# Four attention layers on one core: where TensorE issues the small stages of the multi-head layers, and how the softmax denominators reach the query rows

**Profile.** The page is one execution under the profiler, slowest core; times in us unless marked ns, Lnnn a source line. Parts: engine busy times, 40 slices in busy tenths (PEclk is TensorE's granted clock), DMA queues, the critical chain, the costliest instruction groups (busy, mean ns, idle before and its releaser), DMA issues. The chain is left out here.

```text
span 5185.6 us, 90841 instructions
## 1 busy us (share of the span) xinstructions
PE 4921.5 (95%) x36096; PEld 1985.6 (38%) x36096; DVE 4089.4 (79%) x5804; ACT 3334.6 (64%) x4562; POOL 531.1 (10%) x970
## 2 busy tenths in 40 slices
PE   4999999999999999999999999999699999999998
PEld 1223233322322323232332233222366666666665
DVE  4999998999999999999999999997355555555554
ACT  0777877777777777777777777878344444444443
POOL 3010001001001101100110110000110111011000
PEclk9999999999999999999999999999899999999999
DMA  3001000100100100010010001000000000000001
GB/s 69 1 1 29 2 1 15 15 1 8 22 1 1 22 8 1 12 18 2 1 24 6 2 15 15 1 2 1 7 1 1 1 1 1 1 1 1 1 1 37
DMA packets 49164, 45.64 MB, mean 9 GB/s; under 512 B 13410, under 2 KB 43364, under 8 KB 48740
## 3 DMA queue, kind: packets, MB, share of 16 engines
q1 hardware_dynamic: 48740, 39.83, 4.5%
HBM read 6.17 MB, written 4.72 MB: 2 GB/s over the span
## 5 line engine op out<-in xcount | busy, mean ns | idle before, releaser
L460 ACT ACTIVATE probs<-S 128x768 f32<-128x768 f32 x3456 | 2668.1, 810 | 818.1 <-PE S L702 798.8
L497 DVE TENSOR_REDUCE max_part<-M 128x2 f32<-128x1024 f32 (+1 forms) x1862 | 2266.1, 1217 | 198.0 <-PE M L665 194.5
L712 PE MATMUL O<-probs,v 128*32 128x384 f32 x13824 | 1475.4, 499 | 0.6 <-ACT probs L460 0.5
L665 PE MATMUL M<-ks,qs 48*128 48x512 f16 (+1 forms) x5760 | 1279.4, 366 | 107.7 <-DVE max_part L497 72.9
L507 DVE TENSOR_REDUCE max_part<-M 128x1 f32<-128x512 f32 (+1 forms) x1460 | 993.8, 681 | 51.7 <-PE M L665 51.7
L702 PE MATMUL S<-qs,ks 50*128 50x384 f16 x6912 | 988.6, 327 | 2.6 <-ACT probs L460 2.3
L665 PEld LDWEIGHTS M<-ks,qs 48*128 48x128 f16 x5760 | 320.6, 93 | 1472.8 <-DVE max_part L497 942.0
L1119 DVE TENSOR_REDUCE mxp<-S 128x2 f32<-128x1024 f32 (+1 forms) x432 | 400.4, 955 | 442.8 <-PE S L1281 432.5
L1300 PE MATMUL O<-prT,va 128*128 128x384 f32 x1728 | 685.7, 487 | 0.0
L1073 ACT COPY prT<-Tb 128x384 f32<-128x384 f32 x432 | 206.6, 478 | 603.4 <-PE Tb L1289 603.4
L702 PEld LDWEIGHTS S<-qs,ks 50*128 50x128 f16 x6912 | 347.0, 94 | 376.7 <-ACT probs L460 269.7
(11 more groups left out here) (130 smaller groups left out, 2039.8 us busy)
## 6 DMA issues: line engine op xcount, KB each, us to landing
ks<-k_part SPq DMA_DIRECT2D x192, 72.0 KB, 2.6
qs<-q_part SPq DMA_DIRECT2D x192, 72.0 KB, 2.7
qs<-neg_rows SPq DMA_DIRECT2D x384, 1.5 KB
out_dram<-X SPq DMA_DIRECT2D x4, 1152.0 KB, 10.2
wqkv<-in_L_conv_Wqkv_dram SPq DMA_DIRECT2D x1, 192.0 KB
wqkv<-in_L_conv_w_qkv_dram SPq DMA_DIRECT2D x1, 192.0 KB
wo<-in_L_conv_Wo_dram SPq DMA_DIRECT2D x8, 8.0 KB
wo<-in_L_conv_w_out_dram SPq DMA_DIRECT2D x8, 8.0 KB
```

The lines of the kernel that those rows point to most:

```text
L460: nc.scalar.activation(probs[:, kt % 2, 2 * hp:2 * hp + 2, :], S[:, 2 * hp:2 * hp + 2, 0:QC], ACT.Exp, scale=UNLIFT).then_inc(exp_done, 1)
L497: nc.vector.tensor_reduce(out, of, axis=AX.X, op=ALU.max).then_inc(a_done, 1)
L665: yield nc.tensor.matmul(M[:, bank, w * keys:(w + 1) * keys], qs[rows, r % 2, g, qc, pair, t * P:(t + 1) * P], ks[rows, r % 2, 2 * g + pai ...
L712: mm = nc.tensor.matmul(O[j * HCOL:(j + 1) * HCOL, 0:QC], v[:, r % 2, kt, g * HG + j, :], probs[:, kt % 2, j, :], start=(kt == 0), stop=(k ...
```

**Old kernel.**

- median of 3 runs: 5190.75 us (5186.3 to 5190.78)
- profiled execution: 5187.36 us, its span 5185.6 us
- granted TensorE clock: 0.994 of full speed, that is the 2.4 GHz level
- busy, whole span: PE 95%, DVE 79%, ACT 64%, POOL 10%
- multi-head stretch (200 to 3700 us): of 3500 us PE 3358.43, DVE 3157.00, ACT 2658.28 busy
- weighted sums L712: 13824 matmuls, 1475.4 us busy
- whole-unit reductions L497: 1862, 1217 ns each
- half-unit reductions L507: 1460, 681 ns each

**Computes.**

```python
# x: (4, 48, 48, 128); L = 2304 tokens per image; float32 throughout
def mha(x, Wqkv, bqkv, Wo, bo):                 # layers 0 and 1; layer 1 on a layer norm of x
    q, k, v = split(x @ Wqkv + bqkv)            # 8 heads of 16
    attn = softmax(q @ k.T / sqrt(16), axis=-1) # per head, 2304 x 2304
    return x + (attn @ v).reshape(B, L, C) @ Wo + bo
# layers 2 and 3: group norm, attention with one head of 128, projection, residual
x = layer3(layer2(layer1(layer0(x))))
```

**Change tried.** TensorE now issues both score pairs of a step first, then the first other piece (a small stage or a half unit), then the weighted sum, and then what is left of the row. Before, a small stage stood between the two score pairs, and a second whole unit in front of the weighted sum. The order of the pieces on the other engines is the same. The denominators are brought over by three 128 x 128 transposes of `o_sb` in place of three products with the selector `den_sel`, which goes, and the reciprocal picks column 16 of each 32.

```diff
--- before.py
+++ after.py
@@ -176,7 +176,6 @@
         bits = sb("bits", [P, LAYERS, 2], I32)
         head_scale = sb("head_scale", [P, LAYERS, 2], F32)
         head_bias = sb("head_bias", [P, LAYERS, 2], F32)
-        den_sel = sb("den_sel", [P, HG], F32)
 
         stats = sb("stats", [P, T, 6], F32)
         mean_var = sb("mean_var", [P, T, 2], F32)
@@ -256,7 +255,7 @@
         y_ready = sem("y_ready")
         x_updated = sem("x_updated")
 
-        N_CONST = 9
+        N_CONST = 7
         N_SQUARES = 2
         STACKS = 2 * 2 * BLOCKS
         POOL_MAX_LINKS = 3
@@ -372,13 +371,10 @@
             constant(nc.gpsimd.memset(cols[:, :, 2:3], 1.0))
             constant(nc.gpsimd.memset(v[:, :, :, :, DH:], 1.0))
             constant(nc.gpsimd.memset(ks[:], ROW_UNIT))
-            constant(nc.gpsimd.memset(den_sel[:], 0.0))
             constant(nc.gpsimd.memset(zeros[:], 0.0))
             nc.gpsimd.memset(row_unit[:, 0, :], ROW_UNIT)
             constant(nc.gpsimd.memset(row_unit[:, 1, :], 1.0 / ROW_UNIT))
 
-            constant(nc.gpsimd.affine_select(out=den_sel[:], in_=den_sel[:], compare_op=ALU.not_equal, fill=1.0,
-                                             base=-DH, pattern=[[-HCOL, HG]], channel_multiplier=1))
             pool.wait_ge(w_loaded, 16 * N_WEIGHT_DMAS)
             nc.gpsimd.tensor_tensor(w_square, wqkv[:, :, 0:2 * C], wqkv[:, :, 0:2 * C], ALU.mult).then_inc(squares_set, 1)
             nc.gpsimd.tensor_tensor(col_square[:], cols[:], cols[:], ALU.mult).then_inc(squares_set, 1)
@@ -516,7 +512,7 @@
 
             def invert(n):
                 dve.wait_ge(den_ready, n + 1)
-                nc.vector.reciprocal(den_inv[:], Z[:, 0:COMBOS]).then_inc(inv_ready, 1)
+                nc.vector.reciprocal(den_inv[:].rearrange("p (t j) -> p t j", j=HG), Z[:, 0:QC].rearrange("p (t j r) -> p t j r", j=HG, r=HCOL)[:, :, :, DH]).then_inc(inv_ready, 1)
 
             def normalise(n):
                 dve.wait_ge(wide_ready, n + 1)
@@ -717,7 +713,7 @@
                 pe.wait_ge(*bank2_free(("den", n)))
                 pe.wait_ge(o_copied, n + 1)
                 for t in range(QT):
-                    mm = nc.tensor.matmul(Z[:, t * HG:(t + 1) * HG], o_sb[:, t * P:(t + 1) * P], den_sel[:], start=True, stop=True)
+                    mm = nc.tensor.transpose(Z[:, t * P:(t + 1) * P], o_sb[:, t * P:(t + 1) * P], ident[:])
                 mm.then_inc(den_ready, 1)
 
             def widen(n):
@@ -796,11 +792,8 @@
                     if row and row[0][0] == "A":
                         piece(*row.pop(0))
                     scores(n, kt, 0)
-                    small = bool(row) and row[0][0] != "B"
-                    if small:
-                        piece(*row.pop(0))
                     scores(n, kt, 1)
-                    if row and (row[0][0] == "A" or not small):
+                    if row:
                         piece(*row.pop(0))
                     if kt:
                         weighted(n, kt - 1)
```

**After the run.** Run time stayed within half a per cent, down by 0.43%.

The changed kernel takes 5166.47 us (median of 5 runs, 5164.56 to 5167.64) against 5187.59 us: a ratio of 0.9957, 95% interval 0.9944 to 0.997, about 21 us less. The forecast of 5160 us missed by 6 us. The profiled execution took 5166.47 us, with a span of 5164.8 us and a granted TensorE clock of 0.993.

What follows compares the result with a forecast made beforehand. The prediction took VectorE's maxima to bound the kernel, with TensorE longer in steps with a small stage. Savings of 36 + 30 = 66 us less 38 us given back made about 28 us: 5160 us, between 5115 and 5195.

Steps and rivals of the forecast that it cites:

- What bounds the steps: Multi-head steps: VectorE's maxima run without a gap in plain steps; TensorE takes longer with a small stage, 190 us of waits.
- The denominators by transposes: Denominator steps with one whole unit: transposes and order save an estimated 0.45 us in some 80 steps, 36 us.
- The read through a stride: Reciprocal of the denominators: reading them through a stride costs VectorE nothing that the prediction could see.
- The order in the other steps with one unit: Other small stages with one whole unit: the order saves about 0.15 us in some 200 steps, 30 us.
- The second units: About 110 steps with a second whole unit: it comes later behind the weighted sum, VectorE idles 0.35 us each, 38 us lost.
- The sum: Whole kernel: 66 us saved less 38 us given back, about 28 us less, so 5160 us.
- The way to a slower kernel that the prediction named: Second units lose 0.53 us each, 58 us, the order saves nothing in other stages, 36 us saved: 5213 us; slower 0.17.

**Why the prediction was nearly right in its time and wrong in three of its terms.**

The change made the kernel 21 us faster (5187.59 to 5166.47 us) because steps in which TensorE was the limit got 77 us shorter, while 135 steps with a second whole unit (a second pair of banks that TensorE fills for VectorE's maxima) got 56 us longer. With the second whole unit put back in front of the weighted sum, and all else as changed, the kernel took 5115.38 us, 51 us less: the place of that unit is what ate most of the gain.

- **What bounds the steps: right.** The prediction said that VectorE's maxima run without a gap in plain steps, and that TensorE is the limit where a small stage is added to one whole unit. Plain steps took 1.77 us before and after, and the 268 small steps with one unit got shorter.
- **The denominators by transposes: right in kind, sized too high.** The prediction took 0.45 us off in some 80 steps, 36 us, all out of VectorE's idle 1.03 us. Measured: 0.38 us in 62 steps, 23.7 us, since the other 32 denominator steps have a second unit; VectorE still idles 0.61 us there on average. The read through a stride cost VectorE nothing, as said: 0.22 us before and after. With the transposes alone these steps gained 0.28 us each, the difference of 0.83 and 0.55 us on TensorE, and the kernel took 5169.19 us.
- **The order in the other steps with one unit: right.** Forecast 0.15 us in 200 steps, 30 us; measured 0.165 us in 206, 34 us. A small stage between the score pairs had to wait for bank 2; behind both pairs it waits less (in the widening step 0.17 in place of 0.48 us at its weight loads).
- **The steps with the rows of maxima: missed.** The prediction had no term for the steps in which TensorE turns the rows of maxima; its some 200 other steps are the 206 without them. In these steps (step 14 of a group) a half unit comes behind the rows, and before the change it could start only behind the weighted sum, which the rows' product between the scores had pushed back. These 94 steps went from 2.38 to 2.17 us, 19 us in all. With the rows' product alone put back between the scores the changed kernel took 5185.83 us.
- **The second units: right in sign, mis-sized.** The prediction gave back 38 us, 110 steps at 0.35 us. There are 135, and they lost 0.41 us on average. The forecast of the size started from 0.32 us that TensorE idled ahead of the unit, read in one step; only 45 of the 135 steps, those with an item X or a widening, had that, and they lost 0.21 us. The 58 with K, Q, V or a projection had none and lost 0.58 to 0.74 us, where the prediction had 0.5 as the most. The 32 with denominators had 0.03 us and lost 0.31 us, with 0.28 us less work for TensorE. The count failed because 1862 maxima less 1728 steps, less the 24 made ahead of the first step, leaves out that 25 steps have no whole unit at all.
- **The sum.** Forecast -66 + 38 = -28 us, measured -58 - 19 + 56 - 1 = -22 us in the traces. The steps with one unit saved 8 us less and the second units cost 18 us more than forecast; the 19 us of the rows, which the prediction had not counted, made up for most of it. So it is partly luck that the time came out closer than its parts. The way to a slower kernel that the prediction named, the second units losing 0.53 us each and the order saving nothing elsewhere, did not come: they lost 0.41 us on average, and the order saved 0.165 us in each of the 206 steps.

That the second unit costs time even where TensorE had idled 0.32 us or more in front of it (0.21 us in each of those 45 steps) is the point of the case. That idle time of TensorE cost nothing, since the unit could not start before VectorE's maximum had freed the buffer. Filling it with the weighted sum put 0.85 us ahead of the one thing VectorE waited for next. The whole-unit buffer exists once, so VectorE can't be fed ahead. The Trainium skill, "Perfetto Trace Analysis", section "Matmuls", advises that independent groups of matmuls rotate through different PSUM banks so that the evacuation of one overlaps the matmuls of the next; the trace agrees in that TensorE, with one such buffer, waited 155.1 us in 177 waits after the change for VectorE to have read it. No run here had a second such buffer, so what it would give is not shown.

**What to carry to other kernels.**

When two engines feed each other through one buffer, ask of every step which of the two is the limit, and fill the idle time of the other only with what the limiting engine won't have to wait behind. One rule of order for all steps can be right for some and wrong for others: here the small stages belonged behind the scores, which saved 77 us with the transposes, and the second unit belonged in front of the weighted sum, which gave 51 us more when it was put back there. Count the steps of each kind from the schedule, not from the difference of two totals.

**What the runs showed of the hardware that was not expected.**

In one run TensorE's clock fell ten times in the middle of dense work, at waits of about 1 us. With the new order and the denominators still made by products with 4 columns, it fell to the 1.2 GHz level at the end of, or right behind, ten of the 32 denominator steps with a second unit. The plain step behind each then took 3.0 us at 0.51 of full speed in place of 1.7 us at 1.00 (2.8 us in one case), and in five of the ten the step after it was hit too. The steps hit were 20 us longer in all, of 5215.28 us. Ahead of each fall stood six matmuls of such products, one weighted sum, one whole and one half unit and then a wait of TensorE for VectorE of 1.11 us; the clock fell inside that wait four times and within 0.5 us behind it six times. Neither alone did it: with transposes in the same order the wait was as long and the clock held 1.00 from 200 to 3500 us, and with the products in the old order it did too. The other 22 of the 32 steps had the same products and the same wait and kept the full clock; why ten fell and not these is not shown. The Trainium skill, "TensorE: Matmul & The Clock Gate", section "HAM oscillation — how this bites in real kernels", tells of a kernel whose clock fell back again and again because of waits between its bursts of matmuls; the trace agrees in kind only, with ten falls, each inside or right behind such a wait, while 22 steps with the same wait had none.
